# A four-layer graph network kernel: edge attributes read in two host-made layouts, and one read queue reordered

**Trace summary.** How to read it: one execution, slowest core, us unless ns; L and a number is a source line. 1 busy time by engine, 2 the same in 40 slices (tenths; PEclk the granted TensorE clock), 3 DMA queues, 4 the chain that set the end, 5 groups by cost and what they waited for, 6 DMA issues and landing times. The chain is left out here.

```text
span 1678.3 us, 32722 instructions
## 1 busy us (share of the span) xinstructions
PE 1346.5 (80%) x9827; PEld 1103.2 (66%) x9828; DVE 892.5 (53%) x3140; ACT 662.0 (39%) x1812; POOL 691.3 (41%) x720
## 2 busy tenths in 40 slices
PE   6777887887877888774887998947878888888798
PEld 3444544665666766663765997537768777777786
DVE  6555555544545565556878644524445444444444
ACT  6343334655656555545923210412222222222222
POOL 4555555445544555443000000534544554454440
PEclk8778787787887787776998999769998888898888
DMA  6552231343334443334660000646455655555540
GB/s 194 170 157 77 78 99 46 104 110 98 99 99 119 122 131 115 110 115 128 187 79 32 2 1 1 177 116 179 125 143 129 152 146 140 142 144 142 139 114 23
DMA packets 249545, 188.17 MB, mean 112 GB/s; under 512 B 44345, under 2 KB 227120, under 8 KB 249232
## 3 DMA queue, kind: packets, MB, share of 16 engines
q1 hardware_dynamic: 214442, 136.43, 31.1%
q0 software_dynamic: 22656, 46.87, 9.5%
q10 hardware_dynamic: 12264, 2.70, 0.8%
HBM read 139.70 MB, written 44.28 MB: 110 GB/s over the span
## 5 line engine op out<-in xcount | busy, mean ns | idle before, releaser
L2611 POOL DMA_INDIRECT between<-p_table,src_g x292 | 285.4, 977 | 569.2 <-DMA p_table<-n_nm 285.1
L981 POOL DMA_INDIRECT rows_by_block<-h_t,mean_bc x312 | 300.6, 964 | 280.6 <-issue 88.7
L1114 DVE TENSOR_TENSOR between<-between,acc 128x600 f32 x208 | 161.9, 779 | 209.0 <-remote 146.2
L471 PE MATMUL acc<-ones_b 128*128 128x128 bf16 (+1 forms) x941 | 194.9, 333 | 75.8 <-issue 36.5
L2753 ACT ACTIVATE between<-acc 128x384 f32<-128x384 f32 (+2 forms) x156 | 72.4, 464 | 435.4 <-remote 180.4
L1257 PE MATMUL acc<-n_nm 128*128 128x384 bf16 (+1 forms) x832 | 176.2, 338 | 29.8 <-issue 20.6
L471 PEld LDWEIGHTS acc<-ones_b 128*128 128x128 bf16 x941 | 84.2, 109 | 122.0 <-issue 108.1
L1234 PE MATMUL acc<-weights,x_nm 128*128 128x128 f32 (+1 forms) x586 | 142.9, 400 | 12.9 <-issue 9.9
L2858 PE MATMUL acc<-weights,between 128*128 128x128 f32 x584 | 141.0, 324 | 13.2 <-issue 13.2
L1257 PEld LDWEIGHTS acc<-n_nm 128*128 128x128 bf16 x832 | 82.7, 109 | 96.8 <-issue 62.5
L1078 DVE TENSOR_SCALAR n_nm<-iota_w,agg_sum 128x600 bf16<-128x600 f16 x416 | 141.6, 382 | 0.0
(11 more groups left out here) (298 smaller groups left out, 2873.5 us busy)
## 6 DMA issues: line engine op xcount, KB each, us to landing
h_t<-in_edge_attr SPq DMA_DIRECT2D x78, 256.0 KB
between<-in_edge_attr SPq DMA_DIRECT2D x36, 512.0 KB
between<-in_dst SPq DMA_DIRECT2D x36, 288.0 KB
n_nm<-rows_by_block SPq DMA_DIRECT2D x69, 130.0 KB
h_t<-rows_by_block SPq DMA_DIRECT2D x34, 260.0 KB, 3.2
by_dst<-q_whole_table SPq DMA_DIRECT2D x138, 64.0 KB
x_nm<-rows_by_block SPq DMA_DIRECT2D x30, 260.0 KB
agg_sum<-in_edge_attr SPq DMA_DIRECT2D x25, 256.0 KB
```

What stands on the lines that cost most here:

```text
L471: pe.matmul(acc[:, bank * BANK + skip:(bank + 1) * BANK].rearrange("p (a n) -> p a n", n=P), ones_b[:, :], ones_b[:, :].rearrange("p (a n) ...
L981: pool.indirect_dma_start(rows_by_block, bass.IndirectOffsetOnAxis(ap=place_in_table[:, t:t + 1], axis=0), row_group(g)[:, j, :], None).th ...
L1114: dve.tensor_tensor(between[:, :, bass.ds(first, W)], between[:, :, bass.ds(first, W)], acc[:, o:o + NB * WS].rearrange("p (b w) -> p b w" ...
L2611: pool.indirect_dma_start(got[:, q, j * D:(j + 1) * D], None, p_table, bass.IndirectOffsetOnAxis(ap=src_g[:, n * G + j:n * G + j + 1], axi ...
```

**Starting point.**

| what | value |
|---|---|
| time, median of 3 runs (lowest to highest) | 1263.91 us (1260.96 to 1271.91) |
| span of the profiled execution | 1678.3 us |
| mean granted TensorE clock in it | 0.837 |
| PE / PEld / DVE / ACT / POOL busy, share of span | 80 / 66 / 53 / 39 / 41 % |
| bytes moved, mean rate | 188.17 MB, 112 GB/s |
| DMA packets, of them under 2 KB | 249545, 227120 |
| scatter stage in the profile | about 19 to 774 us |
| last pass, its steps, in the profile | about 1100 to 1670 us |

**Task.**

```python
# edge_attr: (53125, 128), src, dst: (53125,), x: (3125, 128)
def layer0(h):   # sums edge_attr at both ends of every edge
    agg = zeros.at[src].add(edge_attr).at[dst].add(edge_attr)
    return relu(concat(h, agg) @ W1 + b1) @ W2 + b2
def layer1(h):   # sums edge_attr at dst
    agg = segment_sum(edge_attr, dst)
    return relu(concat(h, agg) @ W1 + b1) @ W2 + b2
def layer2(h):   # two normalised graph convolutions, no edge_attr
    ...
def layer3(h):   # a message for every edge, averaged at dst
    m = relu(concat(h[src], h[dst], edge_attr) @ msg_w1 + msg_b1) @ msg_w2 + msg_b2
    agg = segment_sum(m, dst) / max(count, 1)
    return relu(concat(h, agg) @ upd_w1 + upd_b1) @ upd_w2 + upd_b2
for layer in (layer0, layer1, layer2, layer3):
    x = x + layer(relu(layernorm(x)))
```

**Change tried.** Two further inputs are made on the host from edge_attr before the kernel starts: its transpose (128 x 53125), and its rows padded to 130 words and laid out so that each partition's rows of a group lie side by side. In the last pass, the edge term reads its operand from the transpose as loaded; the two transposes of a pair and their copy out of PSUM are gone, and ScalarE's copies end with the last table tile. In the scatter stage a group is one load of 4 x 130 words from each partition; the keys are written once that load has landed, since it now covers their place; and the table reads that belong to group g are issued behind the load of group g + 4.

```diff
@@ scatter stage @@
         def load_group(sp, g):
-            q, e = g % ROWG, g * KC * P
-            if g < GROUPS - 1:
-                sp.dma_start(row_group(g)[:, :, 0:D], ea[e:e + KC * P, :].rearrange("(c p) f -> p c f", p=P)).then_inc(row_in[q].h, 16)
-            else:
-                ...
+            q, c = g % ROWG, g * KC * KW
+            sp.dma_start(row_group(g).rearrange("p c w -> p (c w)"), ea_rows[:, c:c + KC * KW]).then_inc(row_in[q].h, 16)
...
+            READS_AFTER = 4
...
-                        for i in range(g * PG, (g + 1) * PG):
+                        for i in range((g - READS_AFTER) * PG, (g - READS_AFTER + 1) * PG):
                             if i in read_pairs:
                                 early_read(read_pairs[i])
+                    for i in range((GROUPS - READS_AFTER) * PG, PAIRS):
+                        if i in read_pairs:
+                            early_read(read_pairs[i])
...
                     def key_in_row(g):
                         q = g % ROWG
-                        if g >= ROWG:
-                            act.wait_ge(scattered[q].h, scattered[q].at(SC * (g // ROWG)))
+                        act.wait_ge(row_in[q].h, row_in[q].at(16 * (g // ROWG + 1)))
@@ last pass @@
-            rows = whole.take([P, RING, G, D])
+            columns = whole.take([P, RING, SLOT])
-            turned = whole.take([P, MR, (G + 1) * P])
+            turned = whole.take([P, MR, P])
+            TILE_STEPS = TILES_HERE + 2
...
-                        if m + DG <= HERE:
-                            sp.dma_start(rows[:, q:q + DG, :, :], ea[e:e + DG * SLOT, :].rearrange("(s j p) w -> p s j w", s=DG, j=G)).then_inc(dst_in[h].h, 16)
-                        else:
-                            ...
+                        sp.dma_start(columns[:, q:q + DG, :].rearrange("p s e -> p (s e)")[:, 0:w], ea_t[:, e:e + w]).then_inc(dst_in[h].h, 16)
...
                     def out_of_psum(t):
                         act.wait_ge(turn.h, turn.at(t + 1))
-                        if has_pair(t - OFF - MR):
-                            act.wait_ge(made.h, made.at(t - OFF + 1 - MR))
                         o = T_AT + t % 2 * BANK
-                        c0, c1 = 0 if has_pair(t - OFF) else G * P, (G + 1) * P if has_tile(t) else G * P
-                        ins = act.activation(turned[:, t % MR, c0:c1], acc[:, o + c0:o + c1], ACT.Copy)
+                        if has_tile(t):
+                            ins = act.activation(turned[:, t % MR, :], acc[:, o + G * P:o + (G + 1) * P], ACT.Copy)
...
-                        if t < STEPS:
+                        if t < TILE_STEPS:
                             out_of_psum(t)
...
                     def turn_bank(t):
-                        if t >= 2:
+                        if 2 <= t < TILE_STEPS + 2:
                             pe.wait_ge(turn_out.h, turn_out.at(t - 1))
-                        if t >= TILES_HERE + 2:
+                        if t >= TILE_STEPS:
                             stream_ones(pe, T_AT // BANK + t % 2, WARM_SLOT)
-                    def turn_rows(m, j):
-                        ...
-                        return pe.transpose(acc[:, o:o + P], rows[:, q, j, :], ident[:, :])
...
                     def product(m, j):
-                            pe.wait_ge(turn_out.h, turn_out.at(m + OFF + 1))
+                            pe.wait_ge(dst_in[h].h, dst_in[h].at(edges_until(m)))
...
-                        last = pe.matmul(acc[:, o:o + P], turned[:, (m + OFF) % MR, j * P:(j + 1) * P], w_msg[:, 2, :], start=False, stop=True)
+                        last = pe.matmul(acc[:, o:o + P], columns[:, q, j * P:(j + 1) * P], w_msg[:, 2, :], start=False, stop=True)
@@ host @@
+    turned = _np.ascontiguousarray(arrays["in_edge_attr_128"].T)
+    padded = _np.zeros((EC, P, KW), arrays["in_edge_attr_128"].dtype)
+    padded.reshape(EP, KW)[0:E, 0:D] = arrays["in_edge_attr_128"]
+    arrays["in_edge_rows"] = _np.ascontiguousarray(padded.transpose(1, 0, 2)).reshape(P, EC * KW)
```

More of the change, by code:

```diff
@@ L197, in banks, with build @@
     return [(k, BANK * k, min(BANK, NP - BANK * k)) for k in range(BANKS)]
-def build(nc, x, src, dst, ea, l0, l1, l2, l3, out):
+def build(nc, x, src, dst, ea, ea_t, ea_rows, l0, l1, l2, l3, out):
     ctx = ExitStack()
@@ L501, in load_group @@
         def load_group(sp, g):
-            q, e = g % ROWG, g * KC * P
-            if g < GROUPS - 1:
-                sp.dma_start(row_group(g)[:, :, 0:D], ea[e:e + KC * P, :].rearrange("(c p) f -> p c f", p=P)).then_inc(row_in[q].h, 16)
-            else:
-                sp.dma_start(row_group(g)[:, 0:KC - 1, 0:D], ea[e:(EC - 1) * P, :].rearrange("(c p) f -> p c f", p=P)).then_inc(row_in[q].h, 16)
-                sp.dma_start(row_group(g)[0:ELAST, KC - 1, 0:D], ea[(EC - 1) * P:E, :]).then_inc(row_in[q].h, 16)
+            q, c = g % ROWG, g * KC * KW
+            sp.dma_start(row_group(g).rearrange("p c w -> p (c w)"), ea_rows[:, c:c + KC * KW]).then_inc(row_in[q].h, 16)
         with nc.Block() as block:
@@ L976, in _ @@
                         pool.wait_ge(staged.h, staged.at(g + 1))
-                        pool.wait_ge(row_in[q].h, row_in[q].at(16 * (g // ROWG + 1) + 16 * (g == GROUPS - 1)))
+                        pool.wait_ge(row_in[q].h, row_in[q].at(16 * (g // ROWG + 1)))
                         pool.sem_inc(cleared.h, 1)
@@ L1262, in _ @@
                         if c == 0:
-                            pe.wait_ge(row_in[q].h, row_in[q].at(16 * (g // ROWG + 1) + 16 * (g == GROUPS - 1)))
+                            pe.wait_ge(row_in[q].h, row_in[q].at(16 * (g // ROWG + 1)))
                         for j in range(2):
@@ L1272, in place_and_count @@
             for q in range(ROWG):
-                row_in[q].passed(16 * (GROUPS // ROWG + (q == ROWG - 1)))
+                row_in[q].passed(16 * GROUPS // ROWG)
                 scattered[q].passed(SC * GROUPS // ROWG)
@@ L2504, in edges_until @@
                 k = m // DG
-                return 32 * (k // (RING // DG) + 1) + 32 * (k == (HERE - 1) // DG)
+                return 32 * (k // (RING // DG) + 1)
             def window(eng, m):
@@ L2521, in edges @@
                         sp.dma_start(dst_of[:, h, 0:w], dst[e:e + w].partition_broadcast(3 * W)).then_inc(dst_in[h].h, 16)
-                        if m + DG <= HERE:
-                            sp.dma_start(rows[:, q:q + DG, :, :], ea[e:e + DG * SLOT, :].rearrange("(s j p) w -> p s j w", s=DG, j=G)).then_inc(dst_in[h].h, 16)
-                        else:
-                            sp.dma_start(rows[:, q, :, :], ea[e:e + SLOT, :].rearrange("(j p) w -> p j w", j=G)).then_inc(dst_in[h].h, 16)
-                            sp.dma_start(rows[:, q + 1, 0, :], ea[e + SLOT:e + SLOT + P, :]).then_inc(dst_in[h].h, 16)
-                            sp.dma_start(rows[0:ELAST, q + 1, 1, :], ea[e + SLOT + P:E, :]).then_inc(dst_in[h].h, 16)
+                        sp.dma_start(columns[:, q:q + DG, :].rearrange("p s e -> p (s e)")[:, 0:w], ea_t[:, e:e + w]).then_inc(dst_in[h].h, 16)
                     def tile_rows(b):
@@ L2840, in product @@
                         if j == 0:
+                            h = m // DG % (RING // DG)
                             pe.wait_ge(wins_ready.h, wins_ready.at(m + 1))
                             pe.wait_ge(slot_loaded[q].h, slot_loaded[q].at(16 * (m // RING + 1)))
-                            pe.wait_ge(turn_out.h, turn_out.at(m + OFF + 1))
+                            pe.wait_ge(dst_in[h].h, dst_in[h].at(edges_until(m)))
                             if m >= MR:
@@ L2874, in product_tile @@
                         pe.matmul(acc[:, o:o + P], hot_q[:, r, j, :], q_win2[:, u % (2 * BATCHES2), :], start=False, stop=False)
-                        return pe.matmul(acc[:, o:o + P], turned[:, u % MR, G * P:(G + 1) * P], w_msg[:, 2, :], start=False, stop=True)
+                        return pe.matmul(acc[:, o:o + P], turned[:, u % MR, :], w_msg[:, 2, :], start=False, stop=True)
                     def total_tile(u):
@@ L2912, in _ @@
                     for t in range(STEPS + 8):
-                        for j in range(G):
[L2914 to L2924, removed]
+                        if t < STEPS:
+                            turn_bank(t)
+                        if t < TILE_STEPS:
+                            if has_tile(t):
+                                last = turn_tile(t)
+                            if has_tile(t - 2):
+                                last = product_tile(t - 2)
+                            last.then_inc(turn.h, 1)
+                        for j in range(G):
                             if j == 0 and t >= 6:
@@ L3223 @@
     out = nc.dram_tensor("out", (N, D), F32, kind="ExternalOutput").ap()
-    build(nc, *args[0:4], args[4:8], args[8:12], args[12:16], args[16:24], out)
+    turned = _np.ascontiguousarray(arrays["in_edge_attr_128"].T)
+    arrays["in_edge_columns"] = turned
```

(6 more changed lines are left out.)

**Outcome.** Change in run time: -2.6%.

| kernel | median of runs (lowest to highest) | ratio to before, 95% interval |
|---|---|---|
| before | 1265.45 us (1260.96 to 1271.91) | |
| after | 1232.74 us (1227.33 to 1234.19) | 0.9738 [0.9709, 0.9767] |

The change makes the kernel 2.6% faster, 33 us. I had forecast 1205 us, a gain of 59 us.

The account below looks back on a forecast made before the run. TensorE was taken to pace both the last pass and the scatter stage. From 1263.9 us, 57 us came off for the last pass and 2 us for the scatter stage, giving 1205 us, range 1165 to 1240.

Parts of the forecast that it names:

- TensorE paces the last pass: Last pass: TensorE sets the pace, busy 71.33 of 84 us, with about 3.1 us of matmuls in each 3.81 us step.
- 292 x 0.302 = 88 us, 66 us timed, for the transposes: Last pass: two transposes of 302 ns leave each of 146 pairs; 57 us after taking 8 to 10 us off.
- The scale of 0.753: Factor from profile time to timed runs, turning 88 us for the last pass's transposes into 66 us.
- GpSimd has ample slack in the last pass: Last pass: GpSimd's two gathers need 2.55 us a step, below the new step of about 3.2 us in the profile.
- The scatter stage gives about 2 us: Scatter stage: TensorE's, busy 69.20 of 84 us; earlier loads end GpSimd's waits off the path; 2 us gained.
- ScalarE's new wait for the load: Scatter stage: keys' wait has several groups of slack; the 1290 us opposite case has it delay 104 groups by 0.25 us each.

**Why the prediction was right about the direction and its gain almost twice too large.**

The kernel is 33 us faster because TensorE, which set the pace of the last pass, has 292 float32 transposes less, and each was worth about 0.1 us. Putting them back into the changed kernel, with nothing that reads them, cost 27.2 us, 93 ns each. In the profiles the stretch from the first to the last product shrank by 33.1 us, 113 ns a transpose; what this is above the 93 ns is not separated into the shorter copy, the dropped wait and the other loads.

- **TensorE paces the last pass: right.** In the second profile of the unchanged kernel it was busy 59.5 of 60 us there. With the last-pass part of the change alone the kernel took 1233.8 us, with all of it 1232.7, and leaving out one of the two gathers of each pair left the changed kernel's step at 2.31 us.
- **The term that was too large: 292 x 0.302 = 88 us, 66 us timed, for the transposes.** I took a matmul's mean duration in the rows as what leaves with it. But TensorE's records overlap, across groups and within one: 374 records of 301 ns are 112.6 us, and the same row gives them 81.8 us of busy time. In the second profile of the unchanged kernel, count times mean of the ten largest groups of matmuls sums to 581 us in a stretch in which the engine was busy 237.4 us, 2.45 times as much. 273 ns divided by that is 111 ns, and 93 to 113 were measured. The first profile had it too: its ten largest groups sum to 658 us, with the engine busy 303.5 of 370. With that factor of 2.17 the term would have been 41 us, or 31 us by my scale. The busy time alone would have said the same: 303.5 us for 2256 records are 135 ns each, and 237.4 us for 2185 are 109.
- **The scale of 0.753 failed as well, in the other direction.** The first profile spanned 1678 us where the runs took 1264, and I scaled its rows by the quotient. But rows of GpSimd and VectorE did not shrink in a profile of normal length (952 against 948 ns, 409 against 411 ns), and the transpose's row only from 302 to 273. The gaps and the clock differed: 0.85 in my stretch of the first profile, 1.00 in the second. This error hid part of the other. That the measured time is within the range of 1165 to 1240 us is in part luck: without the scale the same working would have given about 1183 us, and a range as wide around that would not have held 1232.7.
- **GpSimd has ample slack in the last pass: wrong.** I set a new step of 3.2 us against 2.55 us of GpSimd. The 2.55 us were nearly right, the step was not: it was 2.57 us and is 2.32, while two gathers need 2.51. The change crosses GpSimd's pace, and only a lead of gathers built up at the start covers it: the last gather started 31 us ahead of the last product before and 5.5 us after. From the changed kernel, leaving out another two matmuls in each pair gave 4 us and leaving out half of the gathers 2 us, each within the noise, but both together gave 22 us. So the gain that was missing was not taken by GpSimd, but the next one would be. A wait for the loads of the table's rows, 22.8 us of 210 with those two matmuls left out, stands right behind it.
- **The scatter stage gives about 2 us: right in size by luck, with the wrong engine.** I called it TensorE's. In the changed kernel a fifth scatter in each of 104 groups cost 129.9 us, 1.25 us each, and this is the 0.96 us of a scatter and the 0.3 us behind it; 416 of them fill the stage's 539 us but for about 16 us. GpSimd paces it and in a profile of normal length waits for no load, so one wide load per group and reads moved behind loads had nothing to earn. The scatter part of the change alone measured 0.9984 [0.9965, 1.0004] of before, the new order of the reads alone 0.9992. The waits of 30 us for edge rows that the first profile showed are not in the second.
- **ScalarE's new wait for the load was harmless:** with the scatter part of the change alone, which has this wait, the kernel took 1263.3 us against 1265.7 for before beside it.
- **The later start of the products, 4.7 us in the profiles, is explained in part.** 2.1 us of it are there already at the first gather (826.6 and 828.7 us), and that is no effect of the change: with only the order of the reads changed, at no cost in time, the first gather starts at 832.0 us. From the first gather to the first product it is 48.1 to 48.6 us in three profiles with the unchanged last pass, and with the changed one, and both gathers of a pair, 50.4 to 51.5 us in five and 47.7 in one. Where these 2 to 3 us come from is open.

The Trainium skill, Perfetto Trace Analysis, section "Tensor Engine Instruction (MATMUL, LD_WEIGHTS)", says that a matmul's window opens when its operands are prefetched and ends at an estimate. The trace fits it: each transpose has a window of 273 ns and a net cost of 93. The same page, section "GPSIMD Engine Instruction", advises to time GpSimd by the distance from one start to the next rather than by a row's length. Here too the trace agrees: 0.96 us in the row, 1.25 us as the price.

**What to carry to other kernels.**

The price of an instruction on TensorE is not the mean of its row. Divide that mean by the overlap: the sum of count times mean over all groups of matmuls, divided by the engine's busy time in the same stretch. The busy column will not do for the sum, since records that overlap within a group are merged in it; it gives 444.5 us here in place of 581. The quotient is an average over all matmuls, and here it came within 20% of what putting the transposes back cost (111 against 93 ns). For each engine, compare its start-to-start pace with the step time before and after a planned cut, and count every short gap, whatever it is put down to. An engine whose gaps are all of one short length has no slack, however low its busy share looks (GpSimd's was 76%, and it paced a whole stage). And when a profile is a third longer than the timed runs, take its counts and, off TensorE, its durations, but neither its waits nor a scale factor.

**What the runs showed of the hardware that I had not expected.**

An indirect DMA of 128 rows costs GpSimd about 1.25 us from start to start, in gathers (1.25) and in scatters (1.26) alike, in every profile of normal length where nothing holds it up; with 104 more of them the kernel took 129.9 us more. Two cuts of matmuls of ones, in the scatter stage and in the tail, brought the granted clock down (0.93 to 0.77 in the first 50 us of the stage, 0.88 to 0.70 in the last 54 us of the kernel) and gained nothing.
